# An AdaLN layer with gated delta attention and routed experts: output turned by chunk, unread matmuls in the first turns, second normalisation, routing and weights' split rebuilt

## The chip, the cores and the metric

The kernel runs on the 8 cores of one Trainium2 chip. Each core computes one sequence of 256 tokens with the same program and its own data. The time is device time in microseconds (us) of the slowest core, as a median of runs. The engines of a core are TensorE (PE in rows, its weight loads PEld), VectorE (DVE), ScalarE (ACT), GpSimd (POOL) and SyncE (SP), which issues most transfers. Each runs its own instructions in order and waits for others on semaphores.

## What is computed

Per sequence x (256 tokens of 256 features), with six modulation vectors from a conditioning vector c:

```python
sa, ca, ga, sb, cb, gb = split(silu(c) @ wmod)      # ga, gb: sign kept, size at least 0.25
h = layernorm(x) * (1 + ca) + sa
qkv, z = h @ W_qkv.T, h @ W_z.T                      # 16 heads, two value heads each
q, k, v = split(causal_conv4(qkv)); k = k / |k|
state = state * decay_t + k_t (beta_t (v_t - k_t state))     # per head and token
o_t = q_t state
y = (rmsnorm(o) * norm_w * silu(z)) @ W_out.T
x = x + ga * y
h = layernorm(x) * (1 + cb) + sb
w = top 4 of 16 experts, chosen within the best 2 of 4 groups, from sigmoid(h @ gate_w.T)
x = x + gb * (sum_e w_e * expert_e(h) + shared(h))   # each a silu(h W1) * (h W3) @ W2
```

## The kernel before

A core works in three phases, each a block of one instruction list per engine, and at the end of a block all engines meet.

The start (start_phase) loads x and the first weights, computes the first modulation vectors, normalises x (NormBuffers.standardise on VectorE, the inverse root by GpSimd in NormBuffers.root) and turns it into hT, features on partitions. Products with hT are made from parts: a high part hh and a rest hl of the activations, Wh and Wl of the weights, and three matmuls hh*Wh, hl*Wh, hh*Wl in place of one.

The attention (attention_phase) handles the 16 heads in 8 units of two heads, the 256 tokens in two chunks of 128. The delta rule within a chunk is solved by building the inverse of a triangular matrix in six levels. A unit passes through some six turns of the loop `for i in TURNS`, and in each turn several units are worked on at different steps; the order of the calls in that loop, one loop per engine, is written out by hand and is all that sets the order. A matrix product lands in one of seven PSUM banks, and BANK_ORDER gives for each bank which step fills it next; wait_free, wait_filled and wait_emptied are the waits for that. Steps named later: project (k, q, v0, v1, z0, z1: h times the weights of a unit), last_tap on ScalarE and convolve on VectorE (the causal convolution, four taps), turn (transposes through the identity), floor_keys and normalise_keys, spread_decay and scan (the decays along a chunk), gram (products of keys and queries), turn_outputs (line 553: the normalised outputs On of a unit transposed), gate_outputs (line 1068: times norm_w and silu(z)), project_outputs (line 564: times W_out, summed in the PSUM tile yacc). In turn 0 only unit 0's k and q, the decays of all units (turn_decays, line 578, and spread_decay, line 454) exist; turn 1 has the rest of unit 0. modulate and spread_gates compute the second half of the modulation in the last turns. keep_busy issues matmuls of the identity on a constant into a bank that nobody reads.

Unit n has two value heads v per head b. The outputs O and On lie as four tiles per chunk c, one for each (b, v). turn_outputs(n, v) turns the tiles of value head v of both chunks, so it waits for both chunks' normalised outputs. gate_outputs and project_outputs go by v as well, and after the last of them VectorE adds yacc times the gate to x (lines 1180, 1183).

The experts (experts_phase) normalise again (lines 82 to 98, root in line 77), turn xn (line 1353), and ScalarE makes hT (line 1416) and from it hh, VectorE hl (line 1501). The router's logits (line 1360) and an exponential on ScalarE start a long chain of small VectorE operations, the routing (lines 1504 to 1537). Meanwhile TensorE runs the first projections `up(s)` (lines 1313 to 1315) of 25 tiles of expert features, shared ones first, 11 tiles ahead of the second projections `down(s)` (line 1339). ScalarE takes the high parts of the weights (Fh, W2h, line 1393 and 1410), GpSimd the low parts (Fl, W2l, lines 1454 and 1448). gate (silu on ScalarE) and half_gate on VectorE follow each tile. When the routing is done the combine weights are turned back, cut in three bf16 parts (split_in_three, lines 213 to 216, and two copies on ScalarE, lines 1430 and 1431) and spread over the features by matmuls (weigh, line 1323); scale multiplies them in, and innerh and innerl (line 1486) split the product for `down`.

## Time and profile before

| | |
|---|---|
| runs, us | 403.38, 404.05, 404.12; median 404.05 |
| profiled execution, us | 404.22; slowest core's span 402.3 |
| spans of the cores 0 to 7, us | 399.7, 399.5, 402.3, 400.4, 402.0, 400.2, 399.8, 402.0 |
| busy on core 2 | PE 354.3 us (88%), DVE 297.5 (74%), ACT 263.0 (65%), POOL 211.6 (53%) |

The page shows the slowest core, core 2. Its slices of about 10 us each give TensorE's granted clock in tenths of full speed: 9965798 for the first seven, and 9 (that is 0.9 or more) from there on. A row of the timeline gives the start in us from the span's start, the length, engine, line, operation, what is written <- what is read, the number of merged instructions, and in brackets the idle time before it with what ended that. Matmuls overlap, so the distance of two starts is what one costs. fp32 matmuls appear as two instructions each in some rows.

### The profile page before, as it was taken

The numbers are of one execution on the slowest core, as the hardware profiler recorded it, in microseconds if no ns is written. First come the engines' busy times: TensorE is split into PE (matmuls) and PEld (weight loads), VectorE is DVE, ScalarE is ACT, GpSimd is POOL, SyncE is SP. The second block draws the span as 40 slices with busy tenths as digits, with TensorE's granted clock in tenths as the row PEclk, the third lists the DMA queues.
The fourth block names the chain that finished last, engine by engine and source line by source line (L and its number), as shares of the span: only waits on it lengthen the run. The fifth ranks groups of instructions, "written<-read, shape, count | busy, mean of one in ns | idle before, by whom it ended". The sixth has DMA issues, their size and how long they took to land. (4 is left out here: it accounts for less than half of the span.)

```text
span 402.3 us, 9190 instructions; the slowest of 8 cores (399.5 to 402.3 us)
## 1 busy us (share of the span) xinstructions
PE 354.3 (88%) x3388; PEld 318.2 (79%) x3388; DVE 297.5 (74%) x633; ACT 263.0 (65%) x700; POOL 211.6 (53%) x188
## 2 busy tenths in 40 slices
PE   2525877999999999999999999998888989989995
PEld 2315676888999999998999999997776647979895
DVE  3567686997997988889789699797342556776865
ACT  2443385688887878788788787786735226566553
POOL 0312474563684684574575477354030435679854
PEclk9965798999999999999999999999999999999999
DMA  7470022040040041023014007203610039600000
GB/s 192 127 226 0 2 76 84 2 158 3 3 160 2 0 151 63 2 80 134 2 54 161 2 3 236 58 0 98 219 55 0 2 96 285 248 2 1 2 1 28
DMA packets 8396, 30.33 MB, mean 75 GB/s; under 512 B 1888, under 2 KB 2624, under 8 KB 7200
## 3 DMA queue, kind: packets, MB, share of 16 engines
q1 hardware_dynamic: 8064, 29.22, 23.2%
q8 instruction: 28, 0.46, 0.4%
q10 hardware_dynamic: 288, 0.52, 0.3%
q14 instruction: 16, 0.13, 0.1%
HBM read 29.47 MB, written 0.26 MB: 74 GB/s over the span
## 5 line engine op out<-in xcount | busy, mean ns | idle before, releaser
L901 POOL TENSOR_TENSOR Wl<-W,Wh 128x512 fp32r<-128x512 f32 x47 | 61.4, 1315 | 27.2 <-ACT Wh L720 27.2
L427 PE MATMUL ps<-hh,Wh 128*128 128x256 f32 x192 | 63.0, 328 | 8.8 <-DVE E L985 4.3
L909 POOL TENSOR_TENSOR U<-Araw,ident 128x512 f16<-128x512 f32 (+1 forms) x32 | 40.7, 1284 | 37.0 <-DVE Araw L1004 37.0
L428 PE MATMUL ps<-hl,Wh 128*128 128x256 f32 x192 | 56.1, 292 | 0.0
L429 PE MATMUL ps<-hh,Wl 128*128 128x256 f32 x192 | 55.9, 291 | 0.0
L775 ACT ACTIVATE XZ<-ps 128x512 f16<-128x512 f32 x80 | 47.5, 601 | 6.9 <-PE ps L498 6.9
L427 PEld LDWEIGHTS ps<-hh,Wh 128*128 128x128 f32 x192 | 38.4, 200 | 11.7 <-issue 11.5
L963 DVE SCALAR_TENSOR_TENSOR rawv<-ps,W,rawv 128x255 f32<-128x255 f32 (+2 forms) x96 | 41.6, 474 | 0.9
L783 ACT ACTIVATE Y<-ps 128x512 f32<-128x512 f32 x48 | 28.8, 600 | 20.2 <-PE ps L516 16.3
L1027 DVE TENSOR_TENSOR N<-ps,mlev 128x256 f16<-128x256 f32 x96 | 38.3, 415 | 2.4 <-PE ps L485 2.2
L428 PEld LDWEIGHTS ps<-hl,Wh 128*128 128x128 f32 x192 | 38.7, 202 | 0.3
L923 POOL TENSOR_TENSOR oscale<-omean,half 128x4 f32<-128x4 f32 x16 | 17.3, 1080 | 40.7 <-ACT omean L815 40.7
L429 PEld LDWEIGHTS ps<-hh,Wl 128*128 128x128 f32 x192 | 38.6, 201 | 0.0
L473 PE MATMUL ps<-Y,U 128*128 128x128 f32 x256 | 35.3, 281 | 2.6 <-issue 2.6
L985 DVE TENSOR_TENSOR_SCAN E<-ps,diagb 128x512 f32<-128x512 f32 x16 | 19.5, 1220 | 21.9 <-PE ps L454 20.4
L473 PEld LDWEIGHTS ps<-Y,U 128*128 128x128 f32 x256 | 31.6, 191 | 3.9 <-issue 3.4
L564 PE MATMUL ps<-WO,gated 128*128 128x256 f32 x128 | 34.3, 394 | 0.0
L720 ACT ACTIVATE Wh<-W 128x512 fp32r<-128x512 f32 x47 | 28.8, 630 | 1.0 <-PEq L116 1.0
L1313 PE MATMUL ps_ffn<-hh,Fh 128*128 128x256 f32 x96 | 28.0, 292 | 0.4 <-issue 0.4
L1314 PE MATMUL ps_ffn<-hl,Fh 128*128 128x256 f32 x96 | 27.1, 283 | 0.0
L1315 PE MATMUL ps_ffn<-hh,Fl 128*128 128x256 f32 x96 | 27.1, 282 | 0.0
L498 PE MATMUL ps<-XZ,N 128*128 128x64 f16 x384 | 25.5, 193 | 0.0
(226 smaller groups left out, 1020.8 us busy)
## 6 DMA issues: line engine op xcount, KB each, us to landing
W<-in_wh SPq DMA_DIRECT2D x8, 1552.0 KB, 8.6
F_rest<-in_fw SPq DMA_DIRECT2D x16, 384.0 KB, 11.2
WO<-in_wo SPq DMA_DIRECT2D x8, 512.0 KB, 3.9
W<-in_fw SPq DMA_DIRECT2D x8, 384.0 KB, 8.5
late<-in_wmod_rest SPq DMA_DIRECT2D x1, 1024.0 KB, 7.2
esel<-in_esel SPq DMA_DIRECT2D x1, 528.0 KB, 9.6
wmod<-in_wmod SPq DMA_DIRECT2D x1, 512.0 KB, 5.7
x<-in_x ACTq DMA_DIRECT2D x1, 256.0 KB, 3.1
```

The costliest lines, as they stand in the source:

```text
L427: pe.matmul(out, Wh[s][:, b, h, :], k.hh[:, h, :], start=(h == 0), stop=False)
L428: pe.matmul(out, Wh[s][:, b, h, :], k.hl[:, h, :], start=False, stop=False)
L429: last = pe.matmul(out, Wl[s][:, b, h, :], k.hh[:, h, :], start=False, stop=(h == KH - 1))
L473: last = pe.matmul(bank(step)[:, q * P:(q + 1) * P], left(q), right(q), start=True, stop=True)
L564: last = pe.matmul(yacc[:, c, :], gated[:, v, j * P:(j + 1) * P], of(WO, n)[:, b, v, :], start=False, stop=True, skip_group_check=True)
L720: act.activation(Wh[s][:], projection_weights(n, step), ACT.Copy).then_inc(high_done[s], 1)
L775: ins = act.activation(both, bank(step).rearrange("p (w j b) -> p w j b", w=2, b=b), ACT.Copy)
L783: empties(act.activation(Y[:, 4 * c:4 * c + 4, :].rearrange("p q n -> p (q n)"), bank(step), ACT.Copy), step)
L901: pool.tensor_tensor(Wl[s][:], projection_weights(n, step), Wh[s][:].bitcast(fp32), ALU.subtract) \
L909: pool.tensor_tensor(out[:, 4 * c:4 * c + 4, :], Araw[:, c].rearrange("p b v t -> p (b v) t"), k.ident[:].unsqueeze(1).broadcast_to([P, 4, ...
L963: last = dve.scalar_tensor_tensor(out[:, b, back:T], src[:, b, 0:T - back], of(W, n)[:, b, tap:tap + 1], out[:, b, back:T], ALU.mult, ALU.add)
L1027: empties(dve.tensor_tensor(half(N[b][:], b, g, 0), columns(bank(step)[:, 0:256], b), mask, ALU.mult), step)
```

## The change

Three edits that touch different stretches stand together.

The first is the order at the attention's end. turn_outputs, gate_outputs and project_outputs go by chunk c in place of value head v: the transposes of chunk c wait for that chunk's outputs alone, GpSimd's normalise_outputs waits only for the same chunk's transposes of the unit before, silz and gated are laid out by chunk. project_outputs sums both value heads into one half of yacc. In turn 10 the last unit's chunk 0 is projected ahead of the transposes of chunk 1. Twelve of the unread matmuls there go; some others move. x is updated chunk by chunk, and the statistics of the second normalisation (bn_stats) are taken right there, ahead of the phase's end.

The second is unread matmuls in turn 0 (8 ahead of turn_decays, 4 behind it, 7 behind spread_decay) and 6 in turn 1 behind the turn of the keys.

The third is in the normalisation and the experts: the moments come from bn_aggr in place of five small operations; GpSimd's first low part waits until xn is there; ScalarE makes hh straight from PSUM while VectorE makes hT half by half and then hl; the first tile's hh matmuls run before hl is there, and the logits come behind the first tile. The three parts of the combine weights are cut with the copies on ScalarE and the subtractions on VectorE, with half_gate and gate between them.

The core of the diff (renamed semaphores and tiles are left out):

```diff
     def standardise(self, dve, k, stats_done, moments_done, var_done, rstd_done, xn_done):
...
-            dve.bn_stats(self.stats[:, j, :], k.x[:, j, :]).then_inc(stats_done, 1)
-        dve.wait_ge(stats_done, CHUNKS)
-        m0, s0, m1, s1 = (self.stats[:, :, c] for c in (1, 2, 4, 5))
-        dve.tensor_tensor(diff[:], m0, m1, ALU.subtract)
-        dve.tensor_tensor(self.spread[:], s0, s1, ALU.add)
-        dve.tensor_tensor(mean[:], m0, m1, ALU.add).then_inc(parts_done, 1)
-        dve.wait_ge(parts_done, 1)
-        dve.tensor_scalar(mean[:], mean[:], 0.5, None, ALU.mult)
-        dve.scalar_tensor_tensor(diff[:], diff[:], 0.25, diff[:], ALU.mult, ALU.mult).then_inc(parts_done, 1)
-        dve.wait_ge(parts_done, 2)
-        dve.scalar_tensor_tensor(var[:], self.spread[:], 1.0 / HID, diff[:], ALU.mult, ALU.add).then_inc(parts_done, 1)
-        dve.wait_ge(parts_done, 3)
-        dve.tensor_scalar(var[:], var[:], LN_EPS, None, ALU.add).then_inc(var_done, 1)
+            dve.wait_ge(stats_done, j + 1)
+            dve.bn_aggr(self.moments[:, j, :], self.stats[:, j, :]).then_inc(moments_done, 1)
+        dve.wait_ge(moments_done, CHUNKS)
+        dve.tensor_scalar(self.rstd[:], self.moments[:, :, 1], LN_EPS, None, ALU.add).then_inc(var_done, 1)
...
-            def turn_outputs(n, v):
-                for c in range(CHUNKS):
-                    pe.wait_ge(o_normed[c], n + 1)
-                step = f"Ot{v}"
+            def turn_outputs(n, c):
+                pe.wait_ge(o_normed[c], n + 1)
+                step = f"Ot{c}"
-                for j in range(4):
-                    b, c = j // 2, j % 2
-                    last = pe.transpose(bank(step)[:, j * P:(j + 1) * P], On[:, 4 * c + 2 * b + v, :], k.ident[:])
+                for q in range(4):
+                    last = pe.transpose(bank(step)[:, q * P:(q + 1) * P], On[:, 4 * c + q, :], k.ident[:])
-            def project_outputs(n, v, b):
-                wait_emptied(pe, f"Ot{v}", n)
+            def project_outputs(n, c, b):
+                wait_emptied(pe, f"Ot{c}", n)
-                for c in range(CHUNKS):
-                    j = 2 * b + c
-                    last = pe.matmul(yacc[:, c, :], gated[:, v, j * P:(j + 1) * P], of(WO, n)[:, b, v, :],
+                for v in range(VPH):
+                    q = 2 * b + v
+                    last = pe.matmul(yacc[:, c, :], gated[:, c, q * P:(q + 1) * P], of(WO, n)[:, b, v, :],
-                if v == 1 and b == PER_UNIT - 1:
-                    last.then_inc(projected, 1)
+                if b == PER_UNIT - 1:
+                    last.then_inc(projected[c], 1)
...
                 at(i - 1, turn, "Kt")
+                if i == 1:
+                    keep_busy(6)
-                at(i - 4, project_outputs, 0, 1)
+                if i < UNITS + 3:
+                    at(i - 4, project_outputs, 0, 1)
...
                 if i == UNITS + 2:
                     spread_gates(1, 1)
+                    keep_busy(1)
...
                 at(i - 4, project_outputs, 1, 1)
-                if i == UNITS + 2:
-                    modulate(2, 1)
-                    modulate(3, 0)
-                    modulate(3, 1)
-                    keep_busy(12)
                 at(i, project, "k", 0)
...
+                at(i - 1, update, 4, 0)
                 if i == UNITS + 2:
-                    keep_busy(4)
-                at(i - 1, update, 4, 0)
+                    project_outputs(UNITS - 1, 0, 0)
+                    project_outputs(UNITS - 1, 0, 1)
+                    modulate(2, 1)
+                    modulate(3, 0)
+                    modulate(3, 1)
+                    keep_busy(3)
                 at(i - 3, turn_outputs, 1)
                 if i == 0:
+                    keep_busy(8)
                     turn_decays()
+                    keep_busy(4)
                 at(i, spread_decay, 0)
-                at(i - 3, project_outputs, 0, 0)
+                if i < UNITS + 2:
+                    at(i - 3, project_outputs, 0, 0)
+                if i == 0:
+                    keep_busy(7)
...
                 if n:
-                    for v in range(VPH):
-                        wait_filled(pool, f"Ot{v}", n - 1)
+                    wait_filled(pool, f"Ot{c}", n - 1)
...
+                at(i - 3, level, 4, 0)
+                at(i - 5, gate_outputs, 0)
                 if i == UNITS + 4:
...
-                at(i - 3, level, 4, 0)
-                at(i - 5, gate_outputs, 0)
                 at(i - 3, level, 4, 1)
...
-            dve.wait_ge(projected, UNITS)
-            dve.tensor_tensor(xadd, yacc, k.gates[:, 0:1, :].broadcast_to([P, CHUNKS, HID]), ALU.mult) \
-               .then_inc(x_step, 1)
-            dve.wait_ge(x_step, 1)
-            dve.tensor_tensor(k.x[:], k.x[:], xadd, ALU.add).then_inc(x_step, 1)
-            dve.wait_ge(x_step, 2)
+            for c in range(CHUNKS):
+                dve.wait_ge(projected[c], UNITS)
+            for c in range(CHUNKS):
+                dve.tensor_tensor(xadd[:, c, :], yacc[:, c, :], k.gates[:, 0, :], ALU.mult).then_inc(x_step, 1)
+                dve.wait_ge(x_step, 2 * c + 1)
+                dve.tensor_tensor(k.x[:, c, :], k.x[:, c, :], xadd[:, c, :], ALU.add).then_inc(x_step, 1)
+                dve.wait_ge(x_step, 2 * c + 2)
+                dve.bn_stats(k.stats2[:, c, :], k.x[:, c, :]).then_inc(k.stats2_done, 1)
...
-                        pe.matmul(up_bank(s, w), high, hh[:, h, :], start=(h == 0), stop=False)
-                        pe.matmul(up_bank(s, w), high, hl[:, h, :], start=False, stop=False)
-                        last = pe.matmul(up_bank(s, w), low, hh[:, h, :], start=False, stop=(h == KH - 1))
+                        pe.matmul(up_bank(s, w), high[:, cols], hh[:, h, :], start=(h == 0), stop=False)
+                        pe.matmul(up_bank(s, w), low[:, cols], hh[:, h, :], start=False, stop=False)
+                    if (s, w) == (0, 0):
+                        pe.wait_ge(hl_done, 1)
+                    for h in range(KH):
+                        cols = slice((2 * w + h) * P, (2 * w + h + 1) * P)
+                        last = pe.matmul(up_bank(s, w), high[:, cols], hl[:, h, :], start=False, stop=(h == KH - 1))
...
-            keep_busy(18)
+            keep_busy(9)
             pe.wait_ge(xn_done, 1)
             for f in range(KH):
...
-            last.then_inc(turned, 1)
-            keep_busy(4)
-            pe.wait_ge(h_done, 1)
...
-            last.then_inc(logits_done, 1)
-            pe.wait_ge(hh_done, 1)
-            pe.wait_ge(hl_done, 1)
+                last.then_inc(turned, 1)
+            def score_experts():
+                pe.wait_ge(h_done, KH)
...
+                last.then_inc(logits_done, 1)
+            keep_busy(3)
+            pe.wait_ge(hh_done, KH)
+                if s == 0:
+                    score_experts()
...
             for f in range(KH):
-                last = act.activation(k.hT[:, f, :], xn_turned[:, f, :], ACT.Identity,
-                                      bias=k.modT[:, 6 + f:7 + f], scale=k.modT[:, 8 + f:9 + f])
-            last.then_inc(h_done, 1)
-            act.wait_ge(h_done, 1)
-            act.activation(hh[:], k.hT[:], ACT.Copy).then_inc(hh_done, 1)
+                if f:
+                    act.wait_ge(h_done, 1)
+                act.activation(hh[:, f, :], xn_turned[f], ACT.Identity,
+                               bias=k.modT[:, 6 + f:7 + f], scale=k.modT[:, 8 + f:9 + f]).then_inc(hh_done, 1)
...
                 gate(s)
+                if s == BACK:
+                    act.wait_ge(comb_back, 1)
+                    act.wait_ge(cleared, 1)
+                    act.activation(comb_high, comb_turned, ACT.Copy).then_inc(high_cut, 1)
-                    act.wait_ge(split_step, 5)
+                    act.wait_ge(rest_cut, 1)
+                    act.activation(middle[:], rows[:], ACT.Copy).then_inc(middle_cut, 1)
+                if s == BACK + 2:
+                    act.wait_ge(rest_cut, 2)
...
             norm.root(pool, k, var_done, rstd_done)
+            pool.wait_ge(xn_done, 1)
...
+            dve.wait_ge(turned, KH)
+            for f in reversed(range(KH)):
+                if f == 0:
+                    dve.wait_ge(hh_done, 1)
+                dve.tensor_scalar(k.hT[:, f, :], xn_turned[f], k.modT[:, 8 + f:9 + f], k.modT[:, 6 + f:7 + f],
+                                  ALU.mult, ALU.add).then_inc(h_done, 1)
+            dve.wait_ge(hh_done, KH)
+            dve.wait_ge(h_done, KH)
+            dve.tensor_tensor(hl[:], k.hT[:], hh[:].bitcast(fp32), ALU.subtract).then_inc(hl_done, 1)
-            dve.wait_ge(hh_done, 1)
-            dve.tensor_tensor(hl[:], k.hT[:], hh[:].bitcast(fp32), ALU.subtract).then_inc(hl_done, 1)
...
                 half_gate(s)
-            dve.wait_ge(cleared, 1)
-            dve.tensor_copy(rows[:], comb_turned).then_inc(split_step, 1)
-            dve.wait_ge(split_step, 1)
-            split_in_three(dve, ALU, split_step, 1, csplit, middle[:], rows[:], EXPERTS)
-            for s in range(BACK + 1, AHEAD + 1):
+            dve.wait_ge(high_cut, 1)
+            dve.tensor_tensor(rows[:], comb_turned, comb_high, ALU.subtract).then_inc(rest_cut, 1)
+            half_gate(BACK + 1)
+            dve.wait_ge(middle_cut, 1)
+            dve.tensor_tensor(rows[:], rows[:], middle[:], ALU.subtract).then_inc(rest_cut, 1)
+            for s in range(BACK + 2, AHEAD + 1):
                 half_gate(s)
```

TensorE in turn 0, from the last matmul of k to the q projections. First before:

```order
L427 MATMUL ps<-hh,Wh 128x256
L428 MATMUL ps<-hl,Wh 128x256
L429 MATMUL ps<-hh,Wl 128x256
L578 MATMUL ps<-ident,O 128x96 x2
L454 MATMUL ps<-dsplit,dsel 128x256 x2
L427 MATMUL ps<-hh,Wh 128x256
L428 MATMUL ps<-hl,Wh 128x256
L429 MATMUL ps<-hh,Wl 128x256
```

and now:

```order
L420 MATMUL ps<-hh,Wh 128x256
L421 MATMUL ps<-hl,Wh 128x256
L422 MATMUL ps<-hh,Wl 128x256
L597 MATMUL ps<-N,ident 128x512 x8
L569 MATMUL ps<-ident,O 128x96 x2
L597 MATMUL ps<-N,ident 128x512 x4
L447 MATMUL ps<-dsplit,dsel 128x256 x2
L597 MATMUL ps<-N,ident 128x512 x7
```

Eight, four and seven matmuls of N on the identity (512 columns each) stand around the turned decays (ident, O) and the spread decays (dsplit, dsel).

TensorE at the attention's end, from the last projection of unit 6. gated times WO are the projections, ident and On the transposes of the outputs, late and scT the modulation, N and ident unread. Before:

```order
L564 MATMUL ps<-WO,gated 128x256 x2
L587 MATMUL ps<-scT,late 128x1 x3
L606 MATMUL ps<-N,ident 128x512 x12
L553 MATMUL ps<-ident,On 128x128 x4
L606 MATMUL ps<-N,ident 128x512 x4
L553 MATMUL ps<-ident,On 128x128 x4
L564 MATMUL ps<-WO,gated 128x256 x8
L606 MATMUL ps<-N,ident 128x512 x8
```

and now, from one matmul ahead of it:

```order
L597 MATMUL ps<-N,ident 128x512
L555 MATMUL ps<-WO,gated 128x256 x2
L544 MATMUL ps<-ident,On 128x128 x4
L555 MATMUL ps<-WO,gated 128x256 x4
L578 MATMUL ps<-scT,late 128x1 x3
L597 MATMUL ps<-N,ident 128x512 x3
L544 MATMUL ps<-ident,On 128x128 x4
L555 MATMUL ps<-WO,gated 128x256 x4
L597 MATMUL ps<-N,ident 128x512 x8
```

The transposes of chunk 0 follow unit 6's projection at once, then four instructions of projection; the modulation and the unread matmuls stand behind these, and only four follow the last transposes.

VectorE at the second normalisation, up to the rest hl of the activations. Before, from the statistics on:

```order
L82 BN_STATS ln_stats<-x 128x6 x2
L86 TENSOR_TENSOR ln_diff<-ln_stats 128x2
L87 TENSOR_TENSOR ln_spread<-ln_stats 128x2
L88 TENSOR_TENSOR ln_mean<-ln_stats 128x2
L90 TENSOR_SCALAR ln_mean<-ln_mean 128x2
L91 SCALAR_TENSOR_TENSOR ln_diff<-ln_diff 128x2
L93 SCALAR_TENSOR_TENSOR ln_var<-ln_spread,ln_diff 128x2
L95 TENSOR_SCALAR ln_var<-ln_var 128x2
L98 TENSOR_SCALAR ln_xn<-x,ln_mean,ln_rstd 128x256 x2
L1498 MEMSET ps_ffn 128x512
L1499 MEMSET csplit 96x128
L1501 TENSOR_TENSOR hl<-hT,hh 128x512
```

and now, from chunk 0's statistics on (the branches are the phase's end):

```order
L1187 BN_STATS ln_stats<-x 128x6
L1183 TENSOR_TENSOR On<-ps,gates 128x256
L1185 TENSOR_TENSOR x<-x,On 128x256
L1187 BN_STATS ln_stats<-x 128x6
L220 UNCONDITIONAL_BRANCH
L1480 UNCONDITIONAL_BRANCH
L83 BN_AGGR ln_moments<-ln_stats 128x2 x2
L85 TENSOR_SCALAR ln_rstd<-ln_moments 128x2
L88 TENSOR_SCALAR ln_xn<-x,ln_moments,ln_rstd 128x256 x2
L1521 TENSOR_SCALAR hT<-ps_ffn,modT 128x256 x2
L1525 TENSOR_TENSOR hl<-hT,hh 128x512
L1526 MEMSET ps_ffn 128x512
```

The statistics stand ahead of the phase's end, chunk by chunk; two aggregations and one addition are left behind it; hT is made here, and the clearing of the sum's bank comes after hl.

## Rows read from the trace of the kernel before

**Rows 1.** Stretches, core 2 (last: core 1): PE, PEld, DVE, ACT, POOL, clock, DMA, GB/s.

```profile
28.00:35.00 7.00, 3.74 (x17) 3.31 (x16) 4.39 (x9) 0.35 (x1) 2.05 (x2) 0.50 0.00 2
...
64.00:68.00 4.00, 3.02 (x17) 2.95 (x18) 2.14 (x6) 1.54 (x3) 3.51 (x3) 0.61 0.00 0
...
100.00:280.00 180.00, 177.83 (x1960) 166.36 (x1959) 155.09 (x327) 144.92 (x408) 111.15 (x94) 1.00 0.21 65
...
64.00:68.00 4.00, 3.67 (x34) 3.00 (x32) 2.39 (x5) 1.08 (x2) 2.33 (x2) 1.00 0.00 0
```

**Rows 2.** Timeline, TensorE, core 2, turns 0 and 1: start, length, instruction [idle before].

```profile
25.30 0.56 PE L578 MATMUL ps<-ident,O 96*128 96x96 f32 x2 [4.21 <-DVE O L1120]
...
27.85 0.61 PE L454 MATMUL ps<-dsplit,dsel 96*128 96x256 bf16 x2 [1.99 <-DVE dsplit L1127]
...
31.72 0.55 PE L427 MATMUL ps<-hh,Wh 128*128 128x256 f32 x1 [3.26 <-DVE E L985]
...
34.41 1.06 PE L443 MATMUL ps<-ident,rawk 128*128 128x128 f32 x4
...
38.35 0.55 PE L427 MATMUL ps<-hh,Wh 128*128 128x256 f32 x1 [2.89 <-DVE KQ L963]
...
46.21 0.36 PE L427 MATMUL ps<-hh,Wh 128*128 128x256 f32 x1 [0.60 <-DVE PT L1012]
```

**Rows 3.** Timeline, VectorE, core 2, the same turns.

```profile
31.49 2.66 DVE L963 SCALAR_TENSOR_TENSOR rawk<-ps,W,rawk 128x255 f32<-128x255 f32 x6
...
35.52 1.78 DVE L963 SCALAR_TENSOR_TENSOR KQ<-ps,W,KQ 128x255 f32<-128x255 f32 x4 [1.38 <-ACT KQ L727]
```

**Rows 4.** Line 529 by source, core 2, then core 1: lengths, first and last start.

```profile
L529 PE MATMUL ps<-EY,Ktok x32: 379/379/463, 85.7 to 301.6; 128*128 128x256 f32 x32
...
L529 PE MATMUL ps<-EY,Ktok x32: 379/379/462, 82.9 to 298.8; 128*128 128x256 f32 x32
```

**Rows 5.** Timeline, TensorE, core 2, end of the attention.

```profile
315.85 2.75 PE L606 MATMUL ps<-N,ident 128*128 128x512 f16 x12
...
320.36 0.63 PE L553 MATMUL ps<-ident,On 128*128 128x128 f32 x4
```

**Rows 6.** Timeline, VectorE, core 2, from there to the routing.

```profile
321.03 0.75 DVE L1068 SCALAR_TENSOR_TENSOR gated<-ps,nw,silz 128x512 f32<-128x512 f32 x1 [0.81 <-PE ps L553]
...
324.48 0.69 DVE L1180 TENSOR_TENSOR On<-ps,gates 128x512 f32<-128x512 f32 x1 [2.70 <-PE ps L564]
...
326.47 0.75 DVE L82 BATCH_NORM_STATS2 ln_stats<-x 128x6 f32<-128x256 f32 x2 [0.57 <-PEq L228]
...
329.03 2.62 DVE L98 TENSOR_SCALAR ln_xn<-x,ln_mean,ln_rstd 128x256 f32<-128x256 f32 x2 [0.81 <-POOL ln_rstd L77]
...
334.12 0.69 DVE L1501 TENSOR_TENSOR hl<-hT,hh 128x512 fp32r<-128x512 f32 x1 [1.70 <-ACT hh L1420]
...
335.63 0.18 DVE L1504 TENSOR_SCALAR score<-score 128x32 f32<-128x32 f32 x1 [0.82 <-ACT score L1422]
```

**Rows 7.** Timeline, GpSimd, core 2, the same stretch.

```profile
317.66 1.04 POOL L929 TENSOR_TENSOR On<-O,oscale 128x512 f32<-128x512 f32 x1 [0.17 <-POOL oscale L923]
...
328.96 5.04 POOL L1454 TENSOR_TENSOR Fl<-W,Fh 128x512 fp32r<-128x512 f32 x4
```

**Rows 8.** Lines 98 and 1486 by source, core 2: shortest/median/longest ns.

```profile
L98 DVE TENSOR_SCALAR ln_xn<-x,ln_mean,ln_rstd x4: 408/880/1351, 6.5 to 330.3; 128x256 f32<-128x256 f32 x4
...
L1486 DVE TENSOR_TENSOR innerl<-inner,innerh x22: 416/422/1512, 359.2 to 396.4; 128x256 fp32r<-128x256 f32 x22
```

**Rows 9.** Timeline, ScalarE, core 2, experts' phase.

```profile
334.10 1.28 ACT L1422 ACT_TABLE_LOAD   x1
...
354.37 0.41 ACT L1430 ACTIVATE csplit<-comb_middle 16x256 bf16<-16x256 bf16 x1 [2.10 <-DVE comb_rows L216]
```

**Rows 10.** Timeline, TensorE, core 2, experts' phase.

```profile
358.06 0.28 PE L1323 MATMUL ps_ffn<-csplit,esel 96*128 96x256 bf16 x1 [0.75 <-DVE inner L1494]
...
361.02 0.35 PE L1339 MATMUL ps_ffn<-W2h,innerh 128*128 128x256 f32 x1 [1.06 <-POOL W2l L1448]
```

80 lines of the change are left out of this document (44 added, 36 removed).

## The prediction

> **What bounds the kernel now.** I read four views, in this order. The busy time by stretch first: from 100 to 280 us TensorE is busy 177.8 of 180 us at its full granted clock (2.4 GHz), so nothing this change does there can win time; but from 28 to 35 us it is busy 3.7 of 7 us at 0.50 (1.2 GHz), and from 64 to 68 us it has 0.61 on average [rows 1]. Then the timeline of TensorE over the first two turns: it idles 4.21, 1.99, 3.26 and 2.89 us, each time waiting for VectorE, and is slow between [rows 2]. Then the same instruction on two cores: the first matmul of line 529 comes at 85.7 us on core 2 and at 82.9 us on core 1, the last at 301.6 and 298.8 us [rows 4]. What a core loses ahead of 86 us it thus carries to the end, to the microsecond; the time counts the slowest core, and core 2 is that. Last the timelines around the second normalisation and the experts: there TensorE is fed by one serial chain through VectorE, GpSimd and ScalarE.
>
> **The first normalisation** (two aggregations for seven small VectorE operations) I cost at 0: TensorE's transposes behind it are queued after the modulation matmuls, and h waits for the first weights' load. That cover is far longer than the half microsecond at stake.
>
> **Unread matmuls in the first turns.** Added: 8 + 4 + 7 in turn 0, 6 in turn 1. One costs 2.75 / 12 = 0.23 us at 2.4 GHz [rows 5], twice that, 0.46, at 1.2. Even at the lower level they take 3.7, 1.8, 3.2 and 2.8 us and stand in idle times of 4.21, 1.99, 3.26 and 2.89 us [rows 2]: so their cost is nothing, narrowly; they delay the matmul behind them only from 0.46 us apiece on.
> What they bring is the level. At 1.2 GHz the twelve q matmuls take 31.72 to 34.41, 2.7 us [rows 2]; half is 1.35, so q would be over at 33.1. ScalarE's tap and VectorE's convolution of q then start when the convolution of k ends (31.49 + 2.66 = 34.15) in place of 35.52 [rows 3], 1.4 us earlier. The convolution's third step follows the squares of the turned keys and keeps 1.2 us of it: z0 at 37.15 for 38.35. Its twelve matmuls give 1.3 more, the turn of the keys, the decays and the gram matmuls behind it about 1.2: v0 comes 3.7 us earlier than its 46.21.
> Bounds: below, a core on which the clock falls again ahead of z0 keeps some 0.8 us (the q matmuls or part of them). Above, the second drop, at 64 to 68 us on core 2 [rows 1], goes too: two more (the stretch has 3.0 us of matmuls at 0.61), 5.0 at most after what the slowest core's later start takes back. Nearest row: core 1 kept the level at 64 to 68 and is 2.8 us ahead [rows 1, 4], some of it by an earlier start. Nothing is added around 64 us, so I keep that drop on some core, and with 0.7 off for the unluckiest core of eight take 3.0.
> Which cores fall where is not written in the program: core 1 and core 2 run the same instructions and part at 64 us [rows 1]. The Trainium skill (TensorE: Matmul & The Clock Gate, What's actually happening) says that the activity check runs free of the kernel's start, so the place of a change of level varies; by that, one of eight cores may still fall in the 2.6 us that stay idle ahead of the turned decays. That is the first rival below.
>
> **The tail by chunk.** Chunk 0's transposes, gate and four projections move up ahead of chunk 1's transposes, into the place of three modulations and twelve unread matmuls, which held TensorE till 315.85 + 2.75 = 318.6 [rows 5]. They need about as long (transposes 0.66, gate 0.75, two handovers 0.3, four matmuls 1.8, modulations 0.6, three unread 0.7, from about 315.5), so chunk 1's transposes start at 320.05 in place of 320.36, its gate at 320.7 in place of 321.03 [rows 5, 6]; GpSimd's normalised outputs (317.66 + 1.04 = 318.70) are there by then [rows 7]. Behind it stand four projections, not what is left of eight: 321.6 + 1.8 = 323.4 in place of 324.48 [rows 6]; 1.0 us won. The gates' arithmetic, five operations of at most 0.69 and two small ones, now runs behind chunk 0's gate, from about 317 to 320.4 at the latest: that leaves chunk 1's gate its place, narrowly; each 0.1 us more would come off the 1.0.
> The close then costs six dependent 128x256 operations at about 0.45, 2.7 us, for two of 0.69; but the statistics lie in it. The phase's change, at 326.47 now, stays there within 0.3. From there to the standardised x it took 2.56 us (326.47 to 329.03) [rows 6]. Two aggregations, of which no row exists, I bound by the router's first small operation (0.18) and by bn_stats (0.75 / 2 = 0.38) [rows 6]: with the addition, as small, 0.54 to 0.94, I take 0.5 as they read six numbers; GpSimd's root 0.8; x standardised from 327.75. Its two operations took 2.62 us beside GpSimd's splits, 1.31 each, where the fastest of that line needs 0.41 [rows 6, 8]. GpSimd now waits for them, so they end at 328.5 in place of 331.65: 3.1 us won. GpSimd's splits start at 328.5 instead of 328.96 [rows 7], so nobody waits for them longer.
>
> **From there to the routing** it took 4.0 us (331.65 to 335.63) [rows 6]: transposes, h, logits, exponential, the last held up by ScalarE's table load, which ends at 334.10 + 1.28 = 335.38 [rows 9], some 0.8 us after the logits. Now the first tile's twelve matmuls stand ahead of the logits, 1.4 us, and under them the load is over in time: 4.0 - 0.8 + 1.4 = 4.6, 4.75 with one more handover. All hangs on hl. Of the tile, four matmuls go ahead of it. If it runs freely, 0.69 us to about 330.95, routing starts at 328.5 + 4.75 = 333.25, 2.4 us earlier. But now it falls into GpSimd's splits (328.5 to 333.5), where at present it stands behind them (334.12; they end at 334.0) [rows 6, 7]. A like VectorE operation with two SBUF inputs, innerl, takes 0.42 or up to 1.51 [rows 8]. So hl behind one split ends at 331.6, routing at 333.9: 1.75 won, and that I take; behind all the splits (334.2) routing would be 0.85 later than now.
> The Trainium skill (GPSIMD Engine Reference, Specifications) has the SBUF interface shared with VectorE, in contention with two-input instructions; by it hl must pay, the trace of innerl agrees (0.42 against 1.51), and the free 2.4 falls away.
>
> **The weights' split.** Now ScalarE sits idle 2.10 us for VectorE's four steps [rows 9], the gates behind it come late, and TensorE waits 0.75 and 1.06 us at 358.06 and 361.02 [rows 10]. With the copies on ScalarE, one gate between each, the last stage is over a microsecond before TensorE asks. What can be won is the two waits, 1.8; less what innerl takes to 361, 0 at worst. I take 1.7. Afterwards the tiles run as now, TensorE bound.
>
> **Sum.** 3.0 + 1.75 + 1.7 = 6.5 us. The profiled execution had 404.22 (span 402.3, the slowest core), 0.17 over the runs' median of 404.05. Forecast: 404.05 - 6.5 = 397.5.
>
> **Rivals.**
> 1. On some core the clock falls again ahead of z0. For: on core 2 idle of 4.21 us ended the level, and 2.6 stay. Against: 8, 4, 7 and 6 fills leave no other idle time above 2 us. 0.8 in place of 3.0: 399.7.
> 2. hl behind all four splits. For: VectorE's two operations took one split each [rows 6, 7]. Against: innerl never lost more than 1.1. 1.75 becomes -0.85: 400.1.
> 3. The second drop goes on all cores, too. For: core 1 does not have it [rows 1]. Against: nothing is filled there. 5.0 in place of 3.0: 395.5.
> 4. Slower: each full turn waits as the tail will, for transposes, gate and handover, about 1.6 us, ahead of the projections. For: the tail's order has nothing between them. Against: in the full turns the other units' matmuls stand between. It decides from 6.5 / 7 = 0.93 us a turn on; with 1.6 the time is 397.5 + 11.2 = 408.7.
>
> **Chances.** Forecast 0.58 (396.2 to 399.0), rival 1 0.18, rival 2 0.08, rival 3 0.08, rival 4 0.08. About 0.2% (0.8 us) is what a measurement of this kernel can tell from no change. Every case but the fourth is faster by more; of the fourth, where the turns wait only about 0.93 us, I count 0.02 as the same. 395.0 to 400.6 leaves out the fourth, half of the third and the tails of the first two.
>
> **What would show it.** Turns: q's twelve matmuls in 1.4 us, granted clock over 0.9 from 31 to 46 us, v0 near 42.5. Tail: the last projection's end near 323.4 less what the turns gave. Normalisation: two standardising operations of 0.4 each. hl: 0.7 or about 1.3. Split: ScalarE's idle of 2.1 gone, no wait of 0.7 at the weights' matmul. The forecast is wrong if line 529's first matmul comes less than 2 us earlier on the slowest core, or routing follows the standardised x by more than 6 us.

## The result and the profile after

| | before | after |
|---|---|---|
| median of runs, us | 404.08 | 398.88 (398.42 to 399.14, 4 runs) |
| ratio, 95% interval | | 0.9874 (0.9857 to 0.9891) |
| profiled execution, us | 404.22 | 399.09 |
| span of the slowest core, us | 402.3 (core 2) | 397.2 (core 2) |
| spans of all cores, us | 399.5 to 402.3 | 394.8 to 397.2 |

The changed kernel is 5.2 us (1.3%) faster; 6.5 were forecast. The page of core 2, the slowest again: span, and the granted clock in tenths by slices of 9.9 us.

```profile
span 397.2 us, 9191 instructions; the slowest of 8 cores (394.8 to 397.2 us)
...
PEclk9998988999999999999999999999999999999999
```

The clock's first seven digits read 9998988 where they read 9965798; one dip is gone, two small ones are left.

**Where the time came from.** On each core I took five starts from the views of single lines: the first and last state matmul (line 529 before, 522 now), the first update of x, the router's first small operation, the first matmul that spreads the combine weights, the last second projection. A view gives starts to 0.1 us. Each cell spans the eight cores.

| us | first state matmul | last state to x | to routing | to weights | to last projection |
|---|---|---|---|---|---|
| before | 82.9 to 85.7 | 22.8 to 22.9 | 11.1 to 11.2 | 19.8 to 19.9 | 42.1 to 42.2 |
| after | 81.5 to 83.9 | 21.9 to 22.0 | 10.4 | 19.9 | 40.5 to 40.6 |
| gain, slowest core | 1.8 | 0.9 | 0.7 | 0 | 1.6 |

From the first to the last state matmul it is 215.9 to 216.0 before and 216.0 to 216.2 now. The sum on core 2 is 5.0 of the 5.1 us that its span lost. Behind the state matmuls all cores agree to 0.2 us, so these stretches are worth more as evidence than any total.

The state matmul by source, core 2, then core 1, as in [rows 4]:

```profile
L522 PE MATMUL ps<-EY,Ktok x32: 378/379/463, 83.9 to 299.9; 128*128 128x256 f32 x32
...
L522 PE MATMUL ps<-EY,Ktok x32: 379/379/463, 83.5 to 299.6; 128*128 128x256 f32 x32
```

TensorE's timeline of the first two turns, core 2, as in [rows 2] (start, length, instruction, idle before):

```profile
25.30 0.36 PE L569 MATMUL ps<-ident,O 96*128 96x96 f32 x2 [1.51 <-DVE O L1121]
25.50 1.03 PE L597 MATMUL ps<-N,ident 128*128 128x512 f16 x4
27.84 0.39 PE L447 MATMUL ps<-dsplit,dsel 96*128 96x256 bf16 x2 [1.32 <-DVE dsplit L1128]
28.07 1.68 PE L597 MATMUL ps<-N,ident 128*128 128x512 f16 x7
31.71 0.36 PE L420 MATMUL ps<-hh,Wh 128*128 128x256 f32 x1 [1.96 <-DVE E L985]
...
37.67 0.36 PE L420 MATMUL ps<-hh,Wh 128*128 128x256 f32 x1 [0.54 <-DVE KQ L963]
...
43.36 0.36 PE L420 MATMUL ps<-hh,Wh 128*128 128x256 f32 x1 [0.35 <-DVE PT L1012]
```

The unread matmuls (N, ident) of these two rows start 0.21 to 0.22 us apart, and 1.32 and 1.96 us of idle time are left behind them. v0's first matmul comes at 43.36 for 46.21. Stretches of core 2 (busy PE, PEld, DVE, ACT, POOL, then the granted clock, DMA share, GB/s), as in [rows 1]:

```profile
32.00:36.00 4.00, 3.46 (x18) 2.60 (x17) 3.37 (x9) 1.43 (x7) 0.00 (x0) 0.60 0.00 0
...
56.00:60.00 4.00, 3.87 (x37) 3.71 (x38) 3.26 (x9) 1.87 (x5) 1.38 (x2) 0.58 0.76 270
...
64.00:68.00 4.00, 3.68 (x23) 3.33 (x21) 1.16 (x3) 1.19 (x2) 2.13 (x2) 0.64 0.00 0
100.00:280.00 180.00, 177.85 (x1961) 166.41 (x1959) 154.40 (x328) 143.64 (x405) 109.60 (x93) 1.00 0.21 67
```

The clock reads 0.60 at 32 to 36 us, 0.58 at 56 to 60 and 0.64 at 64 to 68, a mix of the half level (1.2 GHz) and the full one (2.4 GHz). Before, 56 to 64 us was at 1.00 on this core; its first half:

```profile
56.00:60.00 4.00, 2.55 (x37) 2.11 (x36) 2.93 (x7) 3.58 (x8) 3.29 (x4) 1.00 0.48 152
```

VectorE from the end of the attention to the routing, core 2, as in [rows 6]:

```profile
316.44 1.26 DVE L1096 TENSOR_SCALAR diagb<-gates 128x512 f32<-128x512 f32 x1
...
318.20 0.69 DVE L1100 SCALAR_TENSOR_TENSOR gates<-diagb 128x512 f32<-128x512 f32 x1
...
318.96 0.75 DVE L1068 SCALAR_TENSOR_TENSOR gated<-ps,nw,silz 128x512 f32<-128x512 f32 x1
321.89 0.43 DVE L1183 TENSOR_TENSOR On<-ps,gates 128x256 f32<-128x256 f32 x1 [2.19 <-PE ps L555]
...
326.07 0.74 DVE L88 TENSOR_SCALAR ln_xn<-x,ln_moments,ln_rstd 128x256 f32<-128x256 f32 x2 [0.81 <-POOL ln_rstd L77]
...
328.74 1.22 DVE L1525 TENSOR_TENSOR hl<-hT,hh 128x512 fp32r<-128x512 f32 x1 [0.18 <-ACT hh L1430]
...
332.30 0.18 DVE L1530 TENSOR_SCALAR score<-score 128x32 f32<-128x32 f32 x1 [1.56 <-ACT score L1433]
```

Chunk 1's gate (318.96) starts as the last arithmetic on the gates ends, without idle time. The transposes that it needs end at the same moment (318.32 + 0.60 = 318.92). One step of the arithmetic (316.44) takes 1.26 us; the same step took 0.42 before. It lies beside GpSimd's normalised outputs of chunk 1, which take 1.45 us for 1.04 [rows 7]. VectorE before, then TensorE and GpSimd now:

```profile
316.10 0.42 DVE L1095 TENSOR_SCALAR diagb<-gates 128x512 f32<-128x512 f32 x1
```

```profile
318.32 0.60 PE L544 MATMUL ps<-ident,On 128*128 128x128 f32 x4
```

```profile
315.97 1.45 POOL L929 TENSOR_TENSOR On<-O,oscale 128x512 f32<-128x512 f32 x1
```

The two standardising operations (326.07) take 0.74 us for 2.62, hl 1.22 for 0.69. ScalarE's table load and its first late copy of the split, as in [rows 9], then TensorE at the weights' matmuls, as in [rows 10]:

```profile
328.73 1.28 ACT L1433 ACT_TABLE_LOAD   x1
...
350.64 0.42 ACT L1448 ACTIVATE csplit<-comb_middle 16x256 bf16<-16x256 bf16 x1 [0.23 <-DVE comb_rows L1572]
```

```profile
353.84 0.28 PE L1331 MATMUL ps_ffn<-csplit,esel 96*128 96x256 bf16 x1
...
356.09 0.39 PE L1347 MATMUL ps_ffn<-W2h,innerh 128*128 128x256 f32 x1 [0.40 <-DVE innerl L1505]
```

The table load ends at 330.01, two us before the logits; the copy waits 0.23 us, not 2.10; the weights' matmul that waited 0.75 us waits no more (353.84), the second projection 0.40 us for 1.06.

### The profile page after: what moved, and what is told of

The parts are those of the page before. It is cut to its first block and busy times, and to the rows that moved or that the text cites. A ratio compares the mean times of both kernels' runs of the same rounds, so it can differ in the third digit from the quotient of the medians.

```text
span 397.2 us, 9191 instructions; the slowest of 8 cores (394.8 to 397.2 us)
## 1 busy us (share of the span) xinstructions
PE 354.7 (89%) x3391; PEld 317.5 (80%) x3391; DVE 293.8 (74%) x626; ACT 262.8 (66%) x701; POOL 212.2 (53%) x188
## 5 line engine op out<-in xcount | busy, mean ns | idle before, releaser
L910 POOL TENSOR_TENSOR U<-Araw,ident 128x512 f16<-128x512 f32 (+1 forms) x32 | 40.6, 1281 | 34.8 <-DVE Araw L1004 34.8
L1317 PE MATMUL ps_ffn<-hh,Fh 128*128 128x256 f32 x96 | 25.9, 292 | 0.6 <-ACT hh L1430 0.6
L478 PE MATMUL ps<-XZ,U 128*128 128x64 f16 x384 | 24.8, 195 | 1.1 <-ACT XZ L776 1.1
L555 PEld LDWEIGHTS ps<-WO,gated 128*128 128x128 f32 x128 | 22.2, 191 | 4.1 <-DVE gated L1068 2.2
## 6 DMA issues: line engine op xcount, KB each, us to landing
F_rest<-in_fw SPq DMA_DIRECT2D x16, 384.0 KB, 11.1
```

The costliest lines, as they stand in the source:

```text
L555: last = pe.matmul(yacc[:, c, :], gated[:, c, q * P:(q + 1) * P], of(WO, n)[:, b, v, :], start=False, stop=True, skip_group_check=True)
L910: pool.tensor_tensor(out[:, 4 * c:4 * c + 4, :], Araw[:, c].rearrange("p b v t -> p (b v) t"), k.ident[:].unsqueeze(1).broadcast_to([P, 4, ...
L1317: pe.matmul(up_bank(s, w), high[:, cols], hh[:, h, :], start=(h == 0), stop=False)
```

## The experiments

Theory to be tested: the three stretches behind the state matmuls did what was forecast; the first turns gave 1.8 instead of 3.0 since the clock still falls, ahead of z0 and again where unit 1 is worked on. The main rival: the turns gave their 3.0 and something behind them gave less. The runs came in three groups, each on a chip of its own; the kernel before took 407.64, 407.82 and 407.47 us there (the section on the hardware says where that comes from), so I compare kernels with each other and by the stretches of the table above. Experiment 4, from which the later ones start, ran on the first of these chips only; differences of medians between groups can be off by some tenths (the changed kernel has 398.88 us in the result and 398.46 on the second chip).

**1. Without the unread matmuls of turns 0 and 1.**

```diff
-                    keep_busy(8)
                     turn_decays()
-                    keep_busy(4)
...
-                if i == 0:
-                    keep_busy(7)
...
-                if i == 1:
-                    keep_busy(6)
```

> The changed kernel without the 25 unread matmuls of turns 0 and 1 (8 + 4 + 7 and 6); the tail, the second normalisation, routing and the weights' split stay changed. Theory A: these matmuls are worth what the slowest core's first state matmul moved, 85.7 to 83.9 us, so 1.8: 398.88 + 1.8 = 400.7 us, and that matmul is back at about 85.7. Theory B: they are worth the 3.0 of the forecast and the rest of the change gave only 5.2 - 3.0 = 2.2: 401.9 us. Theory C: they bring nothing and an earlier start of that one profile did: 398.9 us.

Measured: 400.46 us; first state matmul at 82.4 to 84.9 us; all later stretches as in the changed kernel to 0.1 us. On the slowest core, core 2, that matmul is 0.8 us short of the 85.7 of theory A, and 0.7 of it is an earlier start: its first matmul of k comes at 17.87 us, at 18.53 in the kernel before. **The changed kernel once more**, on the second chip:

> The changed kernel, unchanged, beside the others. Theory A (its time is set by the clock falling at 56 to 68 us on every core): 398.9 us again, a good 1.5 us under the 400.46 of the kernel without the fills, spans of the cores 394 to 397.5. Theory B (it suffers where the kernel before suffered, 407.64): 400 to 402 us.

Measured: 398.46 us, ratio 0.9775 (0.9762 to 0.9788) to the kernel before there, first state matmul at 81.5 to 83.4. The unread matmuls are worth 1.6 to 2.0 us by the medians, and 1.3 us counted from k's first matmul to the first state matmul (67.0 us without and 65.7 with them on the core that takes longest). Nothing behind them depends on them: theory A of both.

**2. Unread matmuls where unit 1 is worked on** (into the bank of step S, which nobody has filled by then).

```diff
+                if i == 1:
+                    keep_busy(4, "S")
                 at(i, project, "q", 0)
...
+                if i == 2:
+                    keep_busy(1, "S")
                 at(i - 2, level, 16, 1)
...
+                if i == 2:
+                    keep_busy(3, "S")
                 at(i - 2, level, 32, 1)
+                if i == 2:
+                    keep_busy(1, "S")
                 at(i - 1, project, "z0", 0)
```

> The changed kernel with nine more unread matmuls where unit 1's k and q are made, in turns 1 and 2: four where TensorE waits 1.01 us for the scan ahead of q, one ahead of level 16, three where it waits 0.78 us ahead of level 32, one ahead of z0. Theory A: what ate the turns' gain is the half level of the clock at 56 to 68 us, which after the change shows on every core (q to z0 of unit 1 takes 7.38 us on core 2 where it took 6.28, z0 to v0 7.14 where core 1 before needed 5.81), and it comes of these idle times: both stretches go back to 6.28 and 5.81, 2.4 us on the slowest core, 396.5 us. Theory B: the level falls there whatever is filled in, or somewhat later: 398.5 to 399.2 us. Theory C: the nine matmuls delay unit 0's levels, 9 x 0.22 = 2 us at worst: 400.9 us.

Measured: 397.29 us. From 52 to 72 us every core reads 1.00; the fall between 24 and 40 us is still there on all eight, and so the slowest core's state matmul comes at 82.2. The cause is theory A's, the gain 1.2 to 1.6 us of its 2.4.

**3. As many as fit in turns 0 and 1.**

```diff
-                    keep_busy(8)
+                    keep_busy(15)
                     turn_decays()
-                    keep_busy(4)
+                    keep_busy(9)
...
-                    keep_busy(7)
+                    keep_busy(15)
...
-                    keep_busy(6)
+                    keep_busy(11)
```

> The changed kernel with the unread matmuls of turns 0 and 1 raised from 8, 4, 7 and 6 to 15, 9, 15 and 11, which is as many as fit the idle times that are left (1.5 to 1.9, 1.32, 1.96 and up to 1.44 us) at the full clock, 0.213 us each. Theory A: the half level at 32 to 37 us, still there on seven cores, comes of these idle times and goes: z0 0.8 us earlier on core 2, 398.1 us or less. Theory B: on cores that are at the half level when the matmuls are issued (core 0 and core 6 were, at 24 to 31 us) fifty of them at 0.43 take 21 us for some 12 us of idle time and q and z0 come 3 us or more later on such a core: 401 to 402 us. Theory C: nothing, since what is won here is lost at 56 to 68 us: 398.9 us.

Measured: 398.11 us (396.58 to 398.42). In the profiled execution, the 396.58, no core falls before 60 us, and v0 starts 24.4 us after k's first matmul on every core (27.7 before on core 2, 24.8 in the changed kernel): theory A. One core of eight falls at 60 to 68. In the other executions, of 398.0 to 398.4, the cores' mean clocks (0.989 to 1.0) say that more cores fall; where, no profile shows. TensorE's waits that are left on core 2 (the same columns as above):

```profile
24.64 0.36 PE L569 MATMUL ps<-ident,O 96*128 96x96 f32 x2 [1.11 <-DVE O L1121]
...
27.19 0.39 PE L447 MATMUL ps<-dsplit,dsel 96*128 96x256 bf16 x2 [0.24 <-DVE dsplit L1128]
...
31.06 0.35 PE L420 MATMUL ps<-hh,Wh 128*128 128x256 f32 x1 [0.24 <-DVE E L985]
```

**4. Both.**

> The two together: 15, 9, 15 and 11 unread matmuls in turns 0 and 1 and nine in unit 1's stretch. If idle time of TensorE is what lowers the clock in both places: 396.5 - 0.8 = 395.7 us and no stretch below 0.9 between 24 and 84 us on any core. If each fall moves on to the next gap: 398 to 399 us, with a fall behind 68 us. If the matmuls delay the real work: 401 us or more.

Measured: 396.26 us (395.95 to 396.55), spans 393.4 to 394.2, the first state matmul at 80.1 to 80.8 on all cores. Core 1, the slowest, from 20 to 84 us:

```profile
20.00:84.00 64.00, 57.43 (x527) 43.78 (x527) 53.52 (x114) 40.05 (x89) 32.65 (x28) 1.00 0.23 77
```

Experiments 1 to 4 together: the first state matmul of the slowest core comes at 85.7 before, 83.9 in the changed kernel, 82.2 with unit 1 filled, and 80.8 with both filled. The cores start k's first matmul at 17.5 to 19.0 us, so the stretch from there is the cleaner measure. On the core that takes longest it is 67.1 us before, 67.0 without the unread matmuls, 65.7 in the changed kernel, 64.1 with unit 1 filled, 63.7 with the turns filled (its fastest execution), and 62.6, as on all eight cores, with both. Idle time of TensorE lowers the clock in both places: with both filled, no core falls in either.

The two places are not independent. From unit 1's first q matmul to the first state matmul, seven of eight cores take 25.4 to 25.5 us without any of the unread matmuls, and one 26.7 (in the two profiles of the kernel before, four and six cores take 25.4 to 25.5, the others 26.7 to 27.2). In the changed kernel all eight take 26.5 to 28.1, in both of its profiles. With both places filled all take 25.4 to 25.5 again. So with the 25 matmuls of the change the second fall came to every core; why, no run here shows. The next experiments start from kernel 4, since its eight cores differ by 0.8 us only.

**5. The weights' split in the old way.**

```diff
-                if s == BACK:
-                    act.wait_ge(comb_back, 1)
-                    act.wait_ge(cleared, 1)
-                    act.activation(comb_high, comb_turned, ACT.Copy).then_inc(high_cut, 1)
                 if s == BACK + 1:
-                    act.wait_ge(rest_cut, 1)
-                    act.activation(middle[:], rows[:], ACT.Copy).then_inc(middle_cut, 1)
-                if s == BACK + 2:
-                    act.wait_ge(rest_cut, 2)
+                    act.wait_ge(rest_cut, 5)
...
-            dve.wait_ge(high_cut, 1)
-            dve.tensor_tensor(rows[:], comb_turned, comb_high, ALU.subtract).then_inc(rest_cut, 1)
-            half_gate(BACK + 1)
-            dve.wait_ge(middle_cut, 1)
-            dve.tensor_tensor(rows[:], rows[:], middle[:], ALU.subtract).then_inc(rest_cut, 1)
-            for s in range(BACK + 2, AHEAD + 1):
+            dve.wait_ge(cleared, 1)
+            dve.tensor_copy(rows[:], comb_turned).then_inc(rest_cut, 1)
+            dve.wait_ge(rest_cut, 1)
+            split_in_three(dve, ALU, rest_cut, 1, csplit, middle[:], rows[:], EXPERTS)
+            for s in range(BACK + 1, AHEAD + 1):
                 half_gate(s)
```

> The kernel with filled turns and filled unit 1 (396.26 us, level full throughout), but with the combine weights cut in the old way: all four steps on VectorE, one behind another, ahead of the next gates, and ScalarE's two copies behind them. Theory A: TensorE's waits of 0.75 and 1.06 us come back, which the split was priced at 1.7 for and which the two profiles put at 1.6: 397.9 us. Theory B: what came behind the routing was won elsewhere (earlier start of the first tiles), and TensorE makes the delay good: 396.3 us.

Measured: 398.05 us (four of six executions 397.6 to 398.2; two took 401.5 and 401.7, with cores 4 and 5 at a mean clock of 0.97); weights to last projection 42.1 to 42.2 in place of 40.5 to 40.6 on every core. TensorE, core 0:

```profile
351.87 0.28 PE L1339 MATMUL ps_ffn<-csplit,esel 96*128 96x256 bf16 x1 [0.75 <-DVE inner L1514]
...
354.84 0.36 PE L1355 MATMUL ps_ffn<-W2h,innerh 128*128 128x256 f32 x1 [1.08 <-POOL W2l L1467]
```

The two waits are back almost to the digit (0.75 and 1.06 in [rows 10]): theory A. The split is worth 1.6 us by this stretch.

**6. The old order of the tail** (chunk 0's last projections behind chunk 1's transposes).

```diff
                 if i == UNITS + 2:
-                    project_outputs(UNITS - 1, 0, 0)
-                    project_outputs(UNITS - 1, 0, 1)
                     modulate(2, 1)
...
                 at(i - 3, turn_outputs, 1)
+                if i == UNITS + 2:
+                    project_outputs(UNITS - 1, 0, 0)
+                    project_outputs(UNITS - 1, 0, 1)
```

> The kernel with filled turns and filled unit 1 (396.26 us), but in the last turn the projection of the last unit's chunk 0 stands behind the transposes of chunk 1 again, not ahead of them. Theory A (the forecast's reading: TensorE's order sets the end): eight projections instead of four stand behind chunk 1's gate, the close comes 0.9 us later, 397.2 us. Theory B: VectorE's arithmetic on the gates (315.1 to 318.9 us in the changed kernel's profile, chunk 1's gate at 318.96 right behind it) sets chunk 1's gate; transposes may come earlier without use, chunk 0's projections run under gate 1, and nothing moves: 396.2 to 396.5 us.

Measured: 397.99 us, and neither theory alone. On five cores the stretch from the last state matmul to x stays at 21.9 to 22.0 us (theory B); on three it is 23.4 to 23.5. TensorE's timeline, core 0 (one of the three), then core 2 (one of the five), then core 0's stretch behind the wait:

```profile
313.97 0.66 PE L544 MATMUL ps<-ident,On 128*128 128x128 f32 x4 [1.83 <-POOL On L938]
314.47 5.30 PE L555 MATMUL ps<-WO,gated 128*128 128x256 f32 x16
```

```profile
314.32 0.66 PE L544 MATMUL ps<-ident,On 128*128 128x128 f32 x4 [1.83 <-POOL On L938]
314.81 3.76 PE L555 MATMUL ps<-WO,gated 128*128 128x256 f32 x16
```

```profile
314.00:319.00 5.00, 5.00 (x18) 4.15 (x19) 2.12 (x6) 0.00 (x0) 0.00 (x0) 0.66 0.00 0
```

Both cores wait 1.83 us for GpSimd's outputs. Core 2 then does its sixteen projection records in 3.76 us, core 0 in 5.30, at 0.66. On core 2 the transposes come 17.5 us after the last state matmul, 18.4 in the changed kernel, but chunk 1's gate still waits for VectorE and comes no earlier. The order wins nothing by itself; it fills a wait with projections, and an unfilled wait costs the level on some cores.

**7. GpSimd does not wait for xn.**

```diff
-            pool.wait_ge(xn_done, 1)
```

> The kernel with filled turns and filled unit 1 (396.26 us), without GpSimd's wait for the second normalisation's xn: its first low part of the weights starts right behind the root, as before. From the last unit's sum (the first update of x) to the router's first small operation every core needs 10.4 us now, 11.15 before. Theory A (the forecast's: VectorE's two standardising operations beside a split take 1.3 us each instead of 0.37): xn 1.9 us later, hl perhaps 0.5 cheaper, the stretch 11.8 us, 397.7 us. Theory B (xn was slow before for another reason, the moments' form): the stretch stays at 10.4, 396.3 us.

Measured: 398.95 us (397.88 to 400.51). The stretch to the routing is 12.0 to 12.1 us on four cores and 12.9 to 13.2 on the others. VectorE, core 0, then TensorE, core 1:

```profile
322.74 2.64 DVE L88 TENSOR_SCALAR ln_xn<-x,ln_moments,ln_rstd 128x256 f32<-128x256 f32 x2 [0.81 <-POOL ln_rstd L77]
...
327.30 1.01 DVE L1532 TENSOR_TENSOR hl<-hT,hh 128x512 fp32r<-128x512 f32 x1 [0.18 <-ACT hh L1438]
```

```profile
326.06 0.66 PE L1369 MATMUL ps_ffn<-ident,ln_xn 128*128 128x128 f32 x4 [1.84 <-DVE ln_xn L88]
```

The standardising operations take 2.64 us beside the splits again: theory A, 1.6 us. TensorE's transposes wait 1.84 us for them meanwhile, and on the other four cores the clock falls behind that (0.51 to 0.62 from 328 to 331 us), 1 us more, which no theory had.

**8. hl ahead of GpSimd's second split.**

```diff
                 pool.wait_ge(fh_done, n + 1)
+                if n == 1:
+                    pool.wait_ge(hl_done, 1)
```

> The kernel with filled turns and filled unit 1 (396.26 us), with one more wait on GpSimd: its second low part of the weights starts only when VectorE has made hl. Theory A (hl is slow, 1.22 us, since GpSimd splits beside it, and routing hangs on it): hl takes 0.69 us, the first tile's last matmuls, the logits and the routing come 0.5 us earlier, the stretch from the update of x to the routing 9.9 in place of 10.4 us, 395.8 us. Theory B: the first split alone, which stays beside it, costs hl as much: 396.3 us. Theory C: the second to fourth low parts, 1.2 us later each, hold up the second tile: 396.6 us.

Measured: 398.38 us, 2.1 above kernel 4. The stretch to the routing is 9.8 to 9.9 us, as theory A says, but the next one, to the weights, is 21.2 us on three cores and 22.8 on five, where it was 19.9. Core 0: VectorE, GpSimd, TensorE.

```profile
325.63 0.69 DVE L1535 TENSOR_TENSOR hl<-hT,hh 128x512 fp32r<-128x512 f32 x1 [0.18 <-ACT hh L1438]
...
331.03 0.19 DVE L1551 TENSOR_REDUCE grank<-above 128x8 f32<-128x32 f32 x1
331.25 0.95 DVE L1552 TENSOR_SCALAR grank<-grank 128x8 f32<-128x8 f32 x1
332.24 1.21 DVE L1553 TENSOR_TENSOR masked<-score,grank 128x32 f32<-128x32 f32 x1
```

```profile
330.91 2.49 POOL L1483 TENSOR_TENSOR Fl<-W,Fh 128x512 fp32r<-128x512 f32 x2 [0.64 <-ACT Fh L1413]
```

```profile
334.02 1.49 PE L1355 MATMUL ps_ffn<-W,half 128*128 128x256 f32 x3 [2.37 <-DVEq L1510]
```

hl takes 0.69 us. But GpSimd, 1.2 us later with its splits, is now at the next ones (330.91 to 333.40) when VectorE does the last small steps of the routing: 0.95 and 1.21 us for two that take 0.17 and 0.19 in the changed kernel; the one at 331.03 still takes 0.19. The first gate stands behind them, TensorE waits 2.37 us for it (0.86 in the changed kernel), and five cores fall to the half level behind that. The 0.5 us became 1.3 to 2.9 us elsewhere.

**9. Chunk 1's gate ahead of the last steps on the gates**, and its transposes ahead of the last modulations (close_gates holds the last two steps of take_gates).

```diff
                     project_outputs(UNITS - 1, 0, 1)
-                    modulate(2, 1)
...
-                    keep_busy(3)
                 at(i - 3, turn_outputs, 1)
+                if i == UNITS + 2:
+                    modulate(2, 1)
...
+                    keep_busy(1)
...
                     take_gates()
-                    take_modulation()
...
                 at(i - 5, gate_outputs, 1)
+                if i == UNITS + 4:
+                    close_gates()
+                    take_modulation()
```

> The kernel with filled turns and filled unit 1 (396.26 us), with chunk 1's transposes in the last turn ahead of the last modulations and of one unread matmul (three before), and with VectorE's last two steps on the gates and the modulation's copies behind chunk 1's gate instead of ahead of it. Theory A (chunk 1's gate is held by VectorE's arithmetic on the gates and, beside it, by TensorE's transposes): transposes 0.8 us earlier, when GpSimd's normalised outputs are there; from the last state matmul to the update of x 21.1 in place of 21.9 us, 395.4 us. Theory B: the steps that now stand behind it delay the update of x by as much: 396.3 us. Theory C: with two unread matmuls fewer the clock falls on some core as in the kernel with the old order of the tail, 1.5 us: 397.5 to 398 us.

Measured: 395.35 us (395.04 to 395.39), ratio 0.9699 (0.9686 to 0.9712) to the kernel before there; the stretch to x 21.1 to 21.2 us on every core. VectorE, core 2:

```profile
313.50 1.26 DVE L1105 TENSOR_SCALAR diagb<-gates 128x512 f32<-128x512 f32 x1
315.22 0.75 DVE L1077 SCALAR_TENSOR_TENSOR gated<-ps,nw,silz 128x512 f32<-128x512 f32 x1 [0.47 <-PE ps L544]
...
318.16 0.43 DVE L1196 TENSOR_TENSOR On<-ps,gates 128x256 f32<-128x256 f32 x1 [0.99 <-PE ps L555]
```

The gate now waits 0.47 us for TensorE, not for VectorE: theory A. Two orders changed here, TensorE's and VectorE's; experiment 6 moved TensorE's transposes alone, and nothing came of it. This is the best kernel of the study, 3.1 us below the changed kernel's 398.46. **Together with experiment 8:**

> The last two together: hl ahead of GpSimd's second split, and chunk 1's gate ahead of the last steps on the gates. If both hold they add up, 0.5 + 0.8: 395.0 us, spans 392 to 393.3 us on all cores. If the phases' meeting swallows one of them: 395.4 to 395.8 us. If the clock falls in the tail: 397 us.

Measured: 397.66 us: 21.1 to 21.2 us to x, 9.8 to 9.9 to the routing, and 21.2 or 22.8 behind it. Experiment 8's loss comes along unchanged.

## Why the prediction was right, and where it was wrong

The direction and the range held (395.0 to 400.6), the point was 1.4 us too low, and one term holds nearly all of that.

- **First normalisation, 0:** not contradicted. k's first matmul starts at 18.53 us on core 2 in both profiles, but over the cores at 17.9 to 19.0 before, 17.7 to 18.2 in the second profile of the same kernel, and 17.8 to 18.5 now. Half a microsecond does not show in that.
- **Unread matmuls, 3.0:** wrong, 1.8. Two steps failed. The fit was worked out at the half level ("stand in idle times of 4.21, 1.99, 3.26 and 2.89 us"), but at the full level, which they are to hold, they last half as long and leave 1.3 to 2.0 us idle; so the clock fell ahead of z0 on seven of eight cores, at 24 to 40 us. That is rival 1's event, but not its price of 2.2 us: on core 2 eight of the twelve q matmuls were through before the fall, and v0 came 2.85 us earlier. The forecast had 3.7, of which it took 0.7 off for such a core; without any fall it is 3.3 (experiment 3), so the 3.7 was some 0.4 too much. This step thus explains little of the miss. The other step is "I keep that drop on some core", which takes unit 1's stretch as it was: the drop at 60 to 68 us came to every core, and four, the slowest among them, got one more at 56 to 60, which took 1.1 us back (q to z0 of unit 1 takes 7.38 us, 6.28 before). Experiment 4 has nearly rival 3's 5 us: 85.7 to 80.8.
- **Tail, 1.0:** 0.9 measured, near the forecast in part by luck. The order of projections, to which the forecast gave most of it, is worth nothing while the level holds (experiment 6). From the last state matmul the last gate comes 0.4 us earlier (318.96 - 299.9 for 321.03 - 301.6), and from its start to the update of x it takes 2.93 us for 3.45. Whether the layout by chunk, the unread matmuls that went or the moved modulations give these stays open: none was undone alone. What the forecast called narrow was too narrow. One operation "of at most 0.69" took 1.26 beside GpSimd, and the arithmetic ends no earlier than the transposes, so each by itself would hold chunk 1's gate. Transposes alone earlier won nothing (experiment 6), both together 0.8 us (experiment 9).
- **Second normalisation up to routing, 0.75:** 0.7. xn takes 0.74 us (0.8 forecast), hl 1.22 ("0.7 or about 1.3"), 5.5 us from xn to the routing (5.4). Experiment 7 shows that GpSimd's wait carries it: without the wait the rebuilt stretch takes 12.0 us, 0.9 more than before.
- **Weights' split, 1.7:** 1.6, by the two waits named (experiment 5). 0.40 of the second one is left, for innerl.
- **Rivals 2 and 4** did not come: hl (328.74 to 329.96) was over before the third of the four splits was (331.13); the full turns take 216.0 to 216.2 us for 215.9 to 216.0.
- **Slips in the working.** The idle time left ahead of the turned decays is 4.21 - 8 x 0.23 = 2.4 us, not 2.6. The tail's list adds up to 4.8 us, which puts the transposes at 320.3, not 320.05, so its own terms give 0.8. The 0.5 for aggregations and addition lies under its own lower bound of 0.54; it took 0.46. Core 1 and core 2 do not part at 64 us alone: of the 2.8 us between them 0.3 is the start, 1.2 lies between k and v0, and 1.2 behind unit 1's q.

By the forecast's own test ("line 529's first matmul comes less than 2 us earlier") the turns' term was wrong, and that line shows it first: 83.9 for 85.7.

## What to carry to other kernels

Size unread matmuls for the level that they are to hold: at the full clock they last half as long, and what they leave idle costs the level again, or moves the fall to the next gap. Price every stall of TensorE twice, its own length and matmuls at half pace behind it on some cores; in three experiments here (6 to 8) the second part was 0.9 to 1.6 us behind waits of 1.8 to 2.4. Small VectorE steps took 0.95 and 1.21 us for 0.17 and 0.19 beside GpSimd's splits (experiment 8), so ask of each shifted GpSimd operation which VectorE steps it now lies beside, not only which one it leaves. Count a stretch from its own first instruction on each core, not from the start of the span, where cores differ by a microsecond.
